# Eight transformer blocks as one chunked stage, with weights loaded ahead and norms centred on TensorE

## What was changed

The loop and its stages become one stage for all eight blocks, unrolled. The weights go to two buffers in turn, each loaded as soon as the block two before it is done. Work of neighbouring stages is ordered chunk by chunk with semaphores that count over all blocks, without barriers in between. The norm's centring is now a matmul with I - mean that sums residual and new branch in one PSUM bank (two matmuls per chunk, for one with the mean matrix before); VectorE copies the result out, in place of the residual add and the subtraction. Gain and shift of the norm move from VectorE to ScalarE (Identity with scale and bias), and so do the two clipped bias adds of the feature maps (Relu with scale -1 from PSUM, then Exp with scale -1). The Newton step has three operations in place of four. The diff, without the removed bodies, which stand above, and the list of semaphores:

```diff
-def stage_linear_attention(nc, c, cur, w):
...
-def stage_feed_forward(nc, c, cur, w):
...
+def stage_blocks(nc, c, h, weights):
+    BLOCKS = 8
+    width = sum(BLOCK_COLS.values())
+    units = [(j, k) for j in range(NCH) for k in range(FF)]
+    with Stage(nc, "l2") as st:
+        packed = [st.sb(f"packed{b}", P, width) for b in range(2)]
+        q, low, v, inv, sq = [st.sb(n, P, T) for n in "q low v inv sq".split()]
+        lowk, kk, out = [[st.sb(f"{n}{b}", P, CH) for b in range(2)] for n in ("lowk", "kk", "out")]
+        hid = [st.sb(f"hid{b}", P, CH) for b in range(3)]
+        centre = st.sb("centre", P, P)
+        plus, minus = [[st.sb(f"{n}{b}", P, 2) for b in range(2)] for n in ("plus", "minus")]
+        sums, total = st.sb("sums", P, 2, NCH), st.sb("total", P, 2)
+        var, root, half, rstd = [st.sb(n, P, NT) for n in "var root half rstd".split()]
+        bank = [st.ps(f"bank{b}", P, CH) for b in range(8)]
+        p_hid, p_out = bank[1:4], [bank[0], bank[4]]
+        p_var = (bank[0], bank[7])
+        p_cen = (bank[4:8], [bank[5 + j % 2] for j in range(NCH)])
+        p_rstd = bank[4:8]
+        def part(i, name):
+            at = 0
+            for n, cols in BLOCK_COLS.items():
+                if n == name:
+                    return packed[i % 2][:, at:at + cols]
+                at += cols
...
+        w_in = (w_even, w_odd)
+        loads = lambda i: 16 * (i // 2) + 16
+            @block.sync
+            def _(sp):
+                for i in range(BLOCKS):
+                    if i >= 2:
+                        sp.wait_ge(shifted, 8 * (i - 1))
+                    sp.dma_start(packed[i % 2][:], weights[i]).then_inc(w_in[i % 2], 16)
+                for i in (BLOCKS - 2, BLOCKS - 1):
+                    sp.wait_ge(w_in[i % 2], loads(i))
+                def variance(m, j):
+                    pe.wait_ge(squared, 4 * m + j + 1)
+                    for t in range(4 * j, 4 * j + 4):
+                        last = nc.tensor.matmul(p_var[m % 2][:, t:t + 1], sq[:, t * P:(t + 1) * P], c.mean[:, 0:1],
+                                                start=True, stop=True)
+                    if j == NCH - 1:
+                        last.then_inc(var_done, 1)
+                def spread_rstd(m):
+                    pe.wait_ge(rstd_done, m + 1)
+                    for j in range(NCH):
+                        for t in range(4):
+                            last = nc.tensor.matmul(p_rstd[j][:, t * P:(t + 1) * P],
+                                                    rstd[:, 4 * j + t:4 * j + t + 1].broadcast_to([P, P]), c.ident,
+                                                    start=True, stop=True)
+                        last.then_inc(spread, 1)
+                pe.wait_ge(centre_made, 1)
+                for i in range(BLOCKS):
+                    pe.wait_ge(w_in[i % 2], loads(i))
+                    for u in range(3 * NCH):
+                        j, n = divmod(u, 3)
+                        if i and n == 0:
+                            pe.wait_ge(shifted, 8 * i - 4 + j + 1)
+                        if i and u == 7:
+                            pe.wait_ge(shifted, 8 * i)
+                        if u >= 8:
+                            before, kind = divmod(u - 8, 3)
+                            pe.wait_ge((k_used, q_made, v_used)[kind], 4 * i + before + 1)
+                        nc.tensor.matmul(bank[u % 8][:], part(i, ("Wk", "Wq", "Wv")[n]), h[:, ch(j)],
+                                         start=True, stop=True).then_inc(projected, 1)
+                    def attend(j):
+                        pe.wait_ge(v_made, 4 * i + j + 1)
+                        nc.tensor.matmul(bank[j][:], part(i, "Wo"), v[:, ch(j)], start=True, stop=True).then_inc(attended, 1)
+                    def centre_attention(j):
+                        pe.wait_ge(activated, 4 * i + j + 1)
+                        nc.tensor.matmul(p_cen[0][j][:], centre[:], low[:, ch(j)], start=False, stop=True).then_inc(cen_done, 1)
+                    pe.wait_ge(q_made, 4 * i + 3)
+                    for j in range(NCH):
+                        nc.tensor.matmul(p_cen[0][j][:], centre[:], h[:, ch(j)], start=True, stop=False)
+                    attend(0)
+                    for j in range(1, NCH):
+                        attend(j)
+                        centre_attention(j - 1)
+                    centre_attention(NCH - 1)
+                    for j in range(NCH):
+                        variance(2 * i, j)
+                    spread_rstd(2 * i)
+                    def up(u):
+                        j, k = units[u]
+                        if k == 0:
+                            pe.wait_ge(shifted, 8 * i + j + 1)
+                        if u >= 3:
+                            pe.wait_ge(hid_made, 16 * i + u - 2)
+                        nc.tensor.matmul(p_hid[u % 3][:], part(i, "Wf1")[:, k * P:(k + 1) * P], h[:, ch(j)],
+                                         start=True, stop=True).then_inc(hidden, 1)
+                    def centre_out(j):
+                        pe.wait_ge(out_done, 4 * i + j + 1)
+                        nc.tensor.matmul(p_cen[1][j][:], centre[:], out[j % 2][:], start=False, stop=True).then_inc(cen_done, 1)
+                    up(0)
+                    up(1)
+                    for u, (j, k) in enumerate(units):
+                        if u + 2 < len(units):
+                            up(u + 2)
+                        pe.wait_ge(hid_made, 16 * i + u + 1)
+                        if k == 0 and j >= 2:
+                            pe.wait_ge(out_done, 4 * i + j - 1)
+                        nc.tensor.matmul(p_out[j % 2][:], part(i, "Wf2")[:, k * P:(k + 1) * P], hid[u % 3][:],
+                                         start=(k == 0), stop=(k == FF - 1)).then_inc(summed, 1)
+                        if k == 2 and j:
+                            centre_out(j - 1)
+                        if k == 3:
+                            if j >= 2:
+                                pe.wait_ge(copied, 8 * i + 4 + j - 1)
+                            nc.tensor.matmul(p_cen[1][j][:], centre[:], h[:, ch(j)], start=True, stop=False)
+                    for j in range(NCH - 1):
+                        variance(2 * i + 1, j)
+                    centre_out(NCH - 1)
+                    variance(2 * i + 1, NCH - 1)
+                    spread_rstd(2 * i + 1)
+                def square(m, j):
+                    act.wait_ge(copied, 4 * m + j + 1)
+                    nc.scalar.activation(sq[:, ch(j)], h[:, ch(j)], ACT.Square).then_inc(squared, 1)
+                def inverse_root(m):
+                    nc.scalar.preload_act_table_set("natural_log_exp_and_others")
+                    act.wait_ge(var_read, m + 1)
+                    nc.scalar.activation(root[:], var[:], ACT.Ln).then_inc(rlog, 1)
+                    act.wait_ge(rlog, m + 1)
+                    nc.scalar.activation(root[:], root[:], ACT.Exp, scale=-0.5).then_inc(rroot, 1)
+                def gain_and_shift(m, gain, shift):
+                    for j in range(NCH):
+                        act.wait_ge(scaled, 4 * m + j + 1)
+                        nc.scalar.activation(h[:, ch(j)], h[:, ch(j)], ACT.Identity, scale=gain, bias=shift).then_inc(shifted, 1)
+                for i in range(BLOCKS):
+                    act.wait_ge(signs, 2 * i + 2)
+                    for j in range(NCH):
+                        act.wait_ge(projected, 12 * i + 3 * j + 1)
+                        if j >= 2:
+                            act.wait_ge(k_used, 4 * i + j - 1)
+                        nc.scalar.activation(lowk[j % 2][:], bank[3 * j % 8][:], ACT.Relu, scale=-1.0,
+                                             bias=minus[i % 2][:, 1:2]).then_inc(k_low, 1)
+                        act.wait_ge(projected, 12 * i + 3 * j + 2)
+                        nc.scalar.activation(low[:, ch(j)], bank[(3 * j + 1) % 8][:], ACT.Relu, scale=-1.0,
+                                             bias=minus[i % 2][:, 0:1]).then_inc(q_low, 1)
+                        act.wait_ge(k_low, 4 * i + j + 1)
+                        nc.scalar.activation(lowk[j % 2][:], lowk[j % 2][:], ACT.Exp, scale=-1.0).then_inc(k_exp, 1)
+                        act.wait_ge(q_low, 4 * i + j + 1)
+                        nc.scalar.activation(low[:, ch(j)], low[:, ch(j)], ACT.Exp, scale=-1.0).then_inc(q_exp, 1)
+                    def logarithm(j):
+                        act.wait_ge(den_ready, 4 * i + j + 1)
+                        nc.scalar.activation(inv[:, ch(j)], low[:, ch(j)], ACT.Ln).then_inc(log_done, 1)
+                    def inverse(j):
+                        act.wait_ge(log_done, 4 * i + j + 1)
+                        nc.scalar.activation(inv[:, ch(j)], inv[:, ch(j)], ACT.Exp, scale=-1.0).then_inc(inverted, 1)
+                    def activate(j):
+                        act.wait_ge(attended, 4 * i + j + 1)
```

(165 more changed lines are left out.)

34 lines of the change are left out of this document (8 added, 26 removed).

## The computation

```python
def _layernorm(x, scale, bias):
    m = jnp.mean(x, axis=-1, keepdims=True)
    v = jnp.mean(jnp.square(x - m), axis=-1, keepdims=True)
    return (x - m) * jax.lax.rsqrt(v + EPS_LN) * scale + bias

def _block(x, p):
    Wq, bq, Wk, bk, Wv, bv, Wo, bo, ln1_s, ln1_b, Wf1, bf1, Wf2, bf2, ln2_s, ln2_b = p
    residual = x
    q, k, v = x @ Wq + bq, x @ Wk + bk, x @ Wv + bv
    Q = jax.nn.elu(q) + 1.0
    K = jax.nn.elu(k) + 1.0
    KV = jnp.einsum('nsh,nsh->nh', K, v)
    Ksum = jnp.sum(K, axis=1)
    Z = 1.0 / (Q * Ksum[:, None, :] + EPS_Z)
    V = Q * KV[:, None, :] * Z
    attn = jax.nn.gelu(jnp.einsum('nla,ad->nld', V, Wo) + bo)
    x = _layernorm(attn + residual, ln1_s, ln1_b)
    residual = x
    h = jax.nn.gelu(jnp.einsum('nld,df->nlf', x, Wf1) + bf1)
    ff = jax.nn.gelu(jnp.einsum('nlf,fd->nld', h, Wf2) + bf2)
    x = _layernorm(ff + residual, ln2_s, ln2_b)
    return (x, None)
```

## Where the time went without the edit

| what | value |
|---|---|
| time, median of 3 runs (lowest to highest) | 10175.07 us (10163.58 to 10180.05) |
| the profiled execution: time, span | 10169.66 us, 10167.7 us |
| TensorE busy (share of the span) | 8432.2 us (83%) |
| VectorE busy | 7895.3 us (78%) |
| ScalarE busy | 5774.6 us (57%) |
| granted TensorE clock, mean | 0.936 |

### Profiler output for the unedited kernel

The page is one execution under the profiler, slowest core; times in us unless marked ns, Lnnn a source line. Parts: engine busy times, 40 slices in busy tenths (PEclk is TensorE's granted clock), DMA queues, the critical chain, the costliest instruction groups (busy, mean ns, idle before and its releaser), DMA issues. The chain is left out here.

```text
span 10167.7 us, 147883 instructions
## 1 busy us (share of the span) xinstructions
PE 8432.2 (83%) x27422; PEld 4572.5 (45%) x27422; DVE 7895.3 (78%) x50402; ACT 5774.6 (57%) x36310; POOL 0.2 (0%) x4
## 2 busy tenths in 40 slices
PE   6879567643888888888888888888888888888887
PEld 5763433321444444444444444444444444444442
DVE  4543354456888888888888888888888888888884
ACT  2213133321666666666666766666666666666661
POOL 0000000000000000000000000000000000000000
PEclk7779688876999999999999999999999999999998
DMA  0000000000000000000000000000000000000000
GB/s 25 0 17 0 6 6 6 9 2 11 21 26 18 18 18 18 26 18 18 18 26 18 18 18 18 26 18 18 18 18 26 18 18 18 18 26 18 18 9 11
DMA packets 22048, 164.94 MB, mean 16 GB/s; under 512 B 5742, under 2 KB 10134, under 8 KB 12246
## 3 DMA queue, kind: packets, MB, share of 16 engines
q1 hardware_dynamic: 17803, 152.03, 3.8%
q10 hardware_dynamic: 3403, 4.59, 0.1%
HBM read 154.50 MB, written 2.11 MB: 15 GB/s over the span
## 5 line engine op out<-in xcount | busy, mean ns | idle before, releaser
L1718 PE MATMUL scan_carr<-top_constants 128*128 128x512 f32 x12288 | 5780.0, 606 | 0.0
L1718 PEld LDWEIGHTS scan_carr<-top_constants 128*128 128x128 f32 x12288 | 2179.2, 191 | 1959.7 <-issue 1959.7
L1714 PE MATMUL scan_carr<-scan_hist,top_constants 128*128 128x32 f32 x4096 | 836.8, 287 | 793.3 <-DVE scan_hist L1858 793.3
L1711 PEld LDWEIGHTS scan_carr<-top_constants 128*128 128x128 f32 x4096 | 778.4, 190 | 1049.3 <-issue 1049.3
L1714 PEld LDWEIGHTS scan_carr<-scan_hist,top_constants 128*128 128x128 f32 x4096 | 609.2, 188 | 1020.4 <-DVE scan_hist L1858 1020.4
L1759 ACT ACTIVATE scan_in_act<-scan_to_act 128x16 f32<-128x16 f32 x2048 | 344.1, 168 | 992.0 <-DVE scan_to_act L1827 992.0
L1858 DVE SCALAR_TENSOR_TENSOR scan_hist<-scan_rec,scan_ug 128x32 f32<-128x32 f32 x2048 | 393.6, 192 | 454.3 <-ACT scan_rec L1771 368.9
L1746 ACT ACTIVATE scan_to_dve<-scan_to_act 128x16 f32<-128x16 f32 x2048 | 344.1, 168 | 680.3 <-DVE scan_to_act L1812 680.3
L1711 PE MATMUL scan_carr<-top_constants 128*128 128x32 f32 x4096 | 623.6, 234 | 69.7 <-PEq L54 69.7
L1812 DVE TENSOR_TENSOR_SCAN scan_to_act<-scan_power 128x48 f32<-128x48 f32 x2048 | 546.0, 267 | 104.2
L1825 DVE TENSOR_TENSOR scan_pairs<-scan_to_dve,scan_units 128x32 f32<-128x32 f32 x4096 | 578.7, 183 | 0.0
(11 more groups left out here) (635 smaller groups left out, 13982.4 us busy)
## 6 DMA issues: line engine op xcount, KB each, us to landing
scan_rows<-recurrence_rows SPq DMA_DIRECT2D x64, 2048.0 KB, 7.0
l2a_packed<-in_L_attn SPq DMA_DIRECT2D x8, 774.5 KB, 4.3
top_constants<-in_constants SPq DMA_DIRECT2D x1, 2239.0 KB, 11.1
l0f_w<-in_L_ffn_W SPq DMA_DIRECT2D x1, 2048.0 KB
l0f_w<-in_L_ffn_W ACTq DMA_DIRECT2D x1, 2048.0 KB
mod_w<-in_L_wmod SPq DMA_DIRECT2D x4, 384.0 KB, 4.7
l0a_w_in<-in_L_attn_W_in SPq DMA_DIRECT2D x1, 1160.0 KB, 5.4
top_x<-in_x ACTq DMA_DIRECT2D x1, 1024.0 KB, 10.1
```

The costliest lines, as they stand in the source:

```text
L1711: nc.tensor.matmul(carr[s % 2][:, 0:32], c.mean, c.eps32, start=True, stop=False)
L1714: nc.tensor.matmul(carr[s % 2][:, 0:32], c.mean, hist[b][:, r].rearrange("p c n -> p (c n)"), start=False, stop=True).then_inc(carrier, 1)
L1718: nc.tensor.matmul(carr[(s + 1) % 2][:], c.mean, c.square, start=True, stop=True)
```

## A guess before measuring

No engine was taken as full on average; each stage has its own limit and engines drain between stages. Terms of -5, -9.5, +6 and -12.3 gave -21 a block, about -166 from 10175: 10010 us, range 9960 to 10060.

## Measured

Faster: a run takes 1.7% less time than it did.

| | before | after |
|---|---|---|
| time, median (lowest to highest), us | 10174.15 (10163.58 to 10180.05) | 10000.06 (9996.79 to 10005.31) |
| ratio, 95% interval | | 0.983 (0.9815 to 0.9846) |
| the profiled execution, span | 10167.7 | 9994.8 |
| TensorE, VectorE, ScalarE busy in it | 8432.2, 7895.3, 5774.6 | 8446.2, 7766.9, 5840.0 |

The account below looks back on a forecast made before the run.

Parts of the forecast that it names:

- Feature maps: Projections and feature maps, 23.7 us a block: passes moved to ScalarE save 6.0 us, a longer lead returns 1: -5.
- Attention norm: Last attention to first feed-forward matmul, 23.6 us a block: estimated 14, so -9.5, including a spread of 5.2 us.
- Feed-forward: Feed-forward matmuls, 27.7 us a block with TensorE fully busy: seven centring matmuls added, +6.
- Second norm and load: Last feed-forward matmul to next block's projection, 25.8 us: stage entries and load leave, three chunks' variances move ahead; 13.5, so -12.3.
- The strongest way to a slower kernel: Added matmuls and projections at half clock: fifteen to twenty a block, 0.87 us extra each, plus waits; about 10200 us, slower 0.03.

## Afterwards

### Why the prediction was right, and which terms were off

The forecast was 10010 us, by a sum of -166 us over the eight blocks; the kernel took 10000.06, and by the traces the blocks gave 162.8 us of the 174 (883.8 to 721.0). The other 11 us were not forecast. Nearly all of them lie in the layers ahead of the blocks, which the change leaves alone and which took 1242.8 to 1260.7 us in eight traces; so that the forecast came within 10 us of the time is in part chance.

The main cause of the gain has two parts, each shown by runs that change one thing alone. Drained time, in which engines wait at a stage end or for weights: with only the weights loaded ahead and the loop unrolled, the kernel before took 31.0 us less in the eight blocks, and with all engines joined behind each norm again, the changed kernel's blocks were 52.1 us longer. Moved work: with the two clipped bias adds per chunk (the clips) back on VectorE the changed kernel's blocks were 41.1 us longer, with the residual add and mean subtraction back 27.9. Gain and shift on ScalarE made no difference (720.8 us for 721.0). These add up to 152 of 162.8 us. They were taken from two kernels and need not add exactly; with the new order of VectorE's feature-map passes, about 16 us by the step from chunk to chunk (below), they come to 168, more than the whole, so they overlap. What the other two stage ends per block and the shorter Newton step gave was not tried.

The sum came out near because its errors cancel, and that is partly luck. In the second block the five stretches changed by -22.5 us where -20.8 was forecast, with single terms off by up to 4.3. The last block gained only 10.8 (104.1 to 93.3 us from its first projection), since before it has no load behind it, and after no next block to run beside; the mean over the eight blocks is -20.4.

Term by term, in the second block:

- *Feature maps, forecast -5: six off VectorE, one back for a longer lead (the time from the first projection to VectorE's first pass).* Measured -9.3 (23.7 to 14.4). For the move of the clips the term was right: with them alone back on VectorE the stretch took 19.2 us, 4.8 more, and the lead was 2.0 us there (1362.18 to 1364.17) for 3.5 with the clips on ScalarE (1339.86 to 1343.37). The sum lacked the other 4.5 us, from 23.7 to 19.2 with the same VectorE passes. About 2 of them come from the new order, in which keys and queries alternate (4.48 us for the seven passes of a chunk before, 3.99 in the new order), and 1.9 from a lead that was 3.9 us before (1370.29 to 1374.16). The projections now follow the norm's spread without a gap, and up to VectorE's first pass the granted clock is 1.00, for 0.50 before. The changed kernel's own first block shows the price of a gap: there TensorE had waited 7.5 us for the weights, the granted clock was 0.57 up to the first VectorE pass, and that came 5.1 us after the first matmul (1248.98 to 1254.09).
- *From the feature maps to the last attention matmul: left out of the sum.* It grew by 1.9 us. The changed order does two Ln passes ahead of the first Exp, and VectorE waits 0.90 us for the first centred chunk and copies it ahead of the last values.
- *Attention norm, forecast 14 us.* Measured 14.07. The spread in it was put at 5.2 us and took 6.3, at a granted clock of 0.76 over the stretch, so the rest was shorter than estimated: the hit is partly luck.
- *Feed-forward, forecast +6 for seven matmuls.* Measured +5.0: six of the added matmuls fall between its first and last matmul (38 in 32.78 us, 0.86 each).
- *Second norm and load, forecast 13.5 us, -12.3: stage entries and load leave, and the variances of three of the four chunks move ahead of the last gelu's end.* Measured 15.36, -10.5. The load and the stage entries left; the variances did not move ahead. After the last feed-forward matmul:

```profile
...
1413.37 0.69 ACT L1406 ACTIVATE l_out<-l_bank,l_packed 128x512 f32<-128x512 f32 x1 [2.75 <-PE l_bank L1323]
...
1414.03 2.73 PE L1250 MATMUL l_bank<-top_constants,l_sq 128*128 128x1 f32 x24
...
1416.63 1.51 PE L1312 MATMUL l_bank<-l_out,l_centre 128*128 128x512 f32 x2
...
1419.58 1.87 PE L1250 MATMUL l_bank<-top_constants,l_sq 128*128 128x1 f32 x8 [1.44 <-ACT l_sq L1341]
...
1422.84 6.02 PE L1259 MATMUL l_bank<-top_constants,l_rstd 128*128 128x128 f32 x32 [1.39 <-DVE l_rstd L1448]
...
```

The last gelu ends at 1414.06. The variances of the three earlier chunks, which the program issues behind the last feed-forward matmul, start at 1414.03 and take 2.73 us, and the last centring matmul stands behind them until 1416.63, 2.6 us after its input was there. No run puts that matmul first, so what this order costs stays open. Behind it, the last chunk's variances take 1.87 us, where a quarter of the kernel before's 4.66 us for all four chunks is 1.2, and the spread 6.02 for 5.22: the granted clock in this stretch is 0.67, for 0.79 before.

The strongest way to a slower kernel was that the added matmuls run at the half clock. For most of them it did not come: feature maps and feed-forward, where most of them lie, had a granted clock of 1.00. In the two norms it was 0.76 and 0.67.

One belief behind the experiments fell: that centring on TensorE is a wash, since it costs as many TensorE microseconds as it saves on VectorE. Undone, it cost 27.9 us: in the second block 4.3 us up to the last attention matmul and 2.2 in the norm behind it, against 2.6 saved in the feed-forward. In the kernel so undone VectorE waits 2.17 us for the first chunk's mean ahead of the last values, and the mean's matmul, which waits for VectorE's add, runs at half the speed of the centring one (2.07 us for 1.02). Which of the two costs how much stays open; four matmuls put ahead of the attention matmuls to keep TensorE busy brought nothing back (749.0 us for 748.9).

### What to carry to other kernels

When stages are merged, cost each stretch by the engine that ends it and undo the parts one at a time: of three groups of passes moved off VectorE here, the clips, in a stretch that VectorE ended, were worth 41 us, residual add and mean, with the matmuls that took their place, 28, and gain and shift, behind TensorE's spread, nothing. Look also at each engine's own order: a matmul whose input was there stood 2.6 us behind others here. A join of all engines cost 3.3 us here: the first matmul began 2.2 us after the last chunk's scaling in place of 0.2 ahead of it, and its first six records then took 4.51 us for 2.74. When untouched code scatters by 10 us, cut the changed stretch out of the trace at two events and compare that.

### What the runs showed of the hardware

A VectorE pass that waits for the pass just ahead of it starts later than one that waits for an older pass: 0.45 to 0.46 us after the start of a 0.42 us pass, against 0.33 to 0.34 with another pass in between (the kernel before, and the kernel after with the two clips per chunk back on VectorE). The Trainium skill, page "VectorE: DVE Perf Modes", section "The DRAIN you can't avoid", has it that a semaphore after each operation costs nothing extra over one at the end, in eight copies. That is a comparison of semaphores set, and the section has no time for a wait on the pass just ahead; that wait is what costs 0.12 us a pass in these traces.

With residual add and mean on VectorE, four 512-column matmuls (3.70 us) put ahead of the attention matmuls did not bring those to the full clock: TensorE was idle for 4.2 us behind them, the granted clock up to the last attention matmul was 0.62, for 0.52 without them, and the attention matmul that stands behind the first mean took 1.91 us for its two records, as without them.
